# A seventh slot for the ring of values, pair 2's keys asked for after iteration 1's values, one product moved in the tail

### What is the reference?

```python
# x: (16, 64, 512), ctx: (16, 1601, 512), float32
h = layernorm(x)
q, k, v = h @ Wq.T + bq, ctx @ Wk.T + bk, ctx @ Wv.T + bv
x = x + softmax(q @ k.T / sqrt(512)) @ v            # cross attention, one head of 512
x = x + latent_attention(layernorm(x))              # 16 heads, causal over the 64 tokens
# bitlinear: ternary weights (mean-abs scale), activations rounded to 8 bits per token
x = x + bitlinear(gelu(bitlinear(layernorm(x), W1, b1)), W2, b2)   # 512 -> 2048 -> 512
```

### What was edited?

`VSLOTS` becomes 7. Six slots stay where they were, the seventh is the second half of `k_bd`, a tile that holds raw weights until the eighth of the `lat_units`, and from then on the keys of the latent attention and a row block in its first half. The first load of the new slot waits for those units. As the loads ahead run over `0..VSLOTS`, seven tiles of the next pair are now asked for ahead instead of six, and a later tile waits for the product seven tiles before it. In iteration 1, SyncE issues the loads of tiles 7 to 12 (and so waits for their slots) before the first two key chunks of pair 2; other iterations keep the order. In the tail the second of the four feed-forward products of the last but one pair goes ahead of the reciprocals and the mix on TensorE, and its eviction ahead of `mix_out` on VectorE.

```diff
-KSLOTS, VSLOTS = 4, 6
+KSLOTS, VSLOTS = 4, 7
@@
-        val_ring = sb("val_ring", [P, VSLOTS, PAIR, D])
+        val_ring = sb("val_ring", [P, VSLOTS - 1, PAIR, D])
@@
+        last_slot = k_bd[:, :, :, :].rearrange("p c g k -> p (c g k)")[:, 2 * D:4 * D].rearrange("p (b d) -> p b d", b=PAIR)
+        val_slots = [val_ring[:, n, :, :] for n in range(VSLOTS - 1)] + [last_slot]
@@ load_vals
                     if n >= VSLOTS:
                         sp.wait_ge(sem("pv"), n - VSLOTS + 1)
+                    elif n == VSLOTS - 1:
+                        sp.wait_ge(sem("unit"), 2 * KC)
                     r = P if t < FT else REM_LOAD
-                    to = val_ring[0:r, n % VSLOTS, :, :].rearrange("p b d -> p (b d)")
+                    to = val_slots[n % VSLOTS][0:r, :, :].rearrange("p b d -> p (b d)")
@@ SyncE's loop, iteration i
                 if i + 1 < NP:
                     load_x(i + 1)
+                if i == 1:
+                    load_vals(i, VSLOTS, NT)
+                if i + 1 < NP:
                     load_keys(i + 1, 0)
                     load_keys(i + 1, 1)
-                load_vals(i, VSLOTS, NT)
+                if i > 1:
+                    load_vals(i, VSLOTS, NT)
@@ values
-                                              val_ring[0:r, n % VSLOTS, b, :], start=(t == 0), stop=(t == NT - 1))
+                                              val_slots[n % VSLOTS][0:r, b, :], start=(t == 0), stop=(t == NT - 1))
@@ TensorE's tail
             f_hidden(ja, 0, HB_JA[0])
+            f_hidden(ja, 1, HB_JA[1])
             pe.wait_ge(sem("a_max"), k + 2)
             a_recips(k, banks[2])
             pe.wait_ge(sem("v_out"), k + 1)
             a_mix(k, banks[3])
-            f_hidden(ja, 1, HB_JA[1])
             f_hidden(ja, 2, HB_JA[2])
@@ VectorE's tail
             hidden_out(ja, 0, HB_JA[0])
+            hidden_out(ja, 1, HB_JA[1])
             mix_out(k, banks[3])
-            for n in range(1, 4):
+            for n in range(2, 4):
                 hidden_out(ja, n, HB_JA[n])
```

### What did one profiled run look like?

One profiled execution on the slowest core, in us unless ns is written; L12 is line 12 of the kernel. 1 busy time (PEld: TensorE's weight loads), 2 busy tenths in 40 slices (PEclk: granted clock), 3 DMA queues, 4 the chain that ended last, 5 costly groups with the idle time before them and its releaser, 6 DMA issues.

```text
span 555.1 us, 8734 instructions
## 1 busy us (share of the span) xinstructions
PE 529.8 (95%) x3474; PEld 272.3 (49%) x3474; DVE 347.8 (63%) x712; ACT 174.7 (31%) x420; POOL 40.0 (7%) x49
## 2 busy tenths in 40 slices
PE   9999998979999999999999999999999999989976
PEld 5765253516444644536453644555453644444544
DVE  5346972985796267744795169735784269528786
ACT  0142115231245212440344114431253114521444
POOL 0000110000100011000200011001100011001010
PEclk9999999989999999999999999999999999999999
DMA  7999999996657835783666655692667560420001
GB/s 301 418 416 409 341 421 415 414 341 249 238 181 262 311 106 195 254 300 140 249 241 233 269 178 178 246 349 82 216 236 275 223 226 12 171 83 0 22 0 39
DMA packets 30761, 128.18 MB, mean 231 GB/s; under 512 B 3969, under 2 KB 4609, under 8 KB 29057
## 3 DMA queue, kind: packets, MB, share of 16 engines
q1 hardware_dynamic: 29280, 126.40, 61.0%
q10 hardware_dynamic: 1440, 1.22, 0.7%
HBM read 125.51 MB, written 2.10 MB: 230 GB/s over the span
## 4 chain that ended last, share of the span: by engine, by line
PE 71%; DMA 14%; DVE 12%; SPq 1%; ACT 1%; issue 1%; POOL 0%; DVEq 0%; ACTq 0%
PE psum L361 24%; PE psum L392 11%; PE psum L405 10%; DMA val_ring<-in_vals 8%; PE psum L356 5%; PE psum L509 4%; PE psum L565 4%; DVE small L1086 3%; DMA b_row<-in_w 3%; PE psum L604 3%; DMA key_ring<-in_keys 2%; PE psum L412 2%; DVE f_arena L1098 2%; PE psum L558 2%; DVE f_arena L1099 2%; PE psum L521 1%
## 5 line engine op out<-in xcount | busy, mean ns | idle before, releaser
L405 PE MATMUL psum<-val_ring,p_t 128*64 128x512 f32 (+1 forms) x416 | 99.2, 611 | 10.4 <-DMA val_ring<-in_vals 10.3
L392 PE MATMUL psum<-key_ring,qk_t 128*64 128x400 f32 (+1 forms) x512 | 92.9, 505 | 1.8 <-DMA key_ring<-in_keys 1.8
L405 PEld LDWEIGHTS psum<-val_ring,p_t 128*64 128x64 f32 (+1 forms) x416 | 26.8, 138 | 73.2 <-issue 44.0
L392 PEld LDWEIGHTS psum<-key_ring,qk_t 128*64 128x64 f32 x512 | 34.2, 136 | 52.9 <-issue 50.1
L361 PE MATMUL psum<-wlat_t,x1n_t 128*128 128x512 f32 x128 | 57.7, 596 | 2.0 <-ACT x1n_t L814 1.9
L872 ACT ACTIVATE arena_a<-arena_a,small 128x64 f32<-128x64 f32 x112 | 37.2, 333 | 33.9 <-DVE small L1157 33.9
L307 POOL TENSOR_TENSOR small<-small 128x1 f32<-128x1 f32 x24 | 17.6, 733 | 418.5 <-DVE small L1016 418.5
L361 PE MATMUL psum<-w_raw,f_arena 128*128 128x512 fp8e4 x192 | 43.6, 380 | 0.0
L361 PEld LDWEIGHTS psum<-wlat_t,x1n_t 128*128 128x128 f32 x128 | 23.7, 190 | 27.5 <-issue 24.5
L814 ACT ACTIVATE x1n_t<-psum 128x512 f32<-128x512 f32 x15 | 8.9, 596 | 73.6 <-PE psum L356 73.6
L361 PEld LDWEIGHTS psum<-w_raw,f_arena 128*128 128x128 bf16 x192 | 18.3, 98 | 27.2 <-issue 7.5
(11 more groups left out here) (216 smaller groups left out, 737.1 us busy)
## 6 DMA issues: line engine op xcount, KB each, us to landing
val_ring<-in_vals SPq DMA_DIRECT2D x96, 512.0 KB, 6.3
key_ring<-in_keys SPq DMA_DIRECT2D x48, 800.0 KB, 6.9
key_ring<-in_keys SPq DMA_DIRECT2D x16, 802.0 KB, 6.3
f_arena<-in_w SPq DMA_DIRECT2D x4, 1024.0 KB, 17.0
val_ring<-in_vals SPq DMA_DIRECT2D x8, 320.0 KB, 5.0
f_arena<-in_fold SPq DMA_DIRECT2D x4, 512.0 KB, 5.3
x_in<-in_x SPq DMA_DIRECT2D x8, 256.0 KB, 2.5
w_raw<-in_w SPq DMA_DIRECT2D x2, 1024.0 KB, 19.1
```

Of the source, the lines that this page charges most:

```text
L392: mm = nc.tensor.matmul(bank[b * T:(b + 1) * T, 0:KEYS[c]], qk_t[:, 2 * h + kk, b * T:(b + 1) * T], key_unit(c, h)[:, kk, b, :], start=(h ...
L405: mm = nc.tensor.matmul(banks[0][b * T:(b + 1) * T, :], p_t[0:r, t, b * T:(b + 1) * T], val_ring[0:r, n % VSLOTS, b, :], start=(t == 0), s ...
```

### What were the times without the change?

| what | value |
|---|---|
| time, median of 3 runs | 556.2 us (554.13 to 557.58) |
| the profiled execution: its own time, its span | 557.04 us, 555.1 us |
| busy: TensorE, VectorE, ScalarE | 529.8, 347.8, 174.7 us |
| DMA, mean over the span | 231 GB/s |
| TensorE's waits on values, 50 to 84 us (iteration 0) | 1.1 us |
| 84 to 140 us (iteration 1) | 4.1 us, in 5 waits |
| five stretches from 140 to 445 us (iterations 2 to 6) | 0.4, 0.3, 0.4, 0.6, 0.9 us |
| 445 to 500 us (iteration 7) | 2.4 us, in 3 waits |
| DMA share and GB/s, 84 to 140 us | 0.91, 346 |
| DMA share and GB/s, 140 to 200 us | 0.63, 229 |

### What was expected?

The prediction took TensorE, busy 95% of the span, to set the end where the change acts. Gains of 2.0 + 1.0 + 2.6 + 1.2 + 0.6 = 7.4 us gave 548.8 us, range 545.5 to 552.5.

### Faster or slower?

Change in run time: -0.83%.

The kernel with the change took 551.87 us (548.19 to 555.28) against 556.2 us (552.81 to 560.66) before, the medians of 19 runs each. The ratio is 0.9917, with a 95% interval of 0.9893 to 0.9942, or 3.2 to 6.0 us of 556.2. Its profiled execution took 550.71 us and spans 548.8 us at a mean granted clock of 0.994 (before: 0.997).

The account below looks back on a forecast made before the run.

Parts of the forecast that it names:

- the terms for iterations 0 and 1: Gains forecast ahead of and in iteration 1: 1.0 us from a shorter wait for ScalarE's copy, 2.0 us from values in time.
- that for iterations 2 to 6: Value loads of iterations 2 to 6: tile 12 asked for 0.94 us sooner covers waits of 0.3 to 0.9; 2.6 us.
- Iteration 1: Turning of the attention's weights starts near 123.9 instead of 126.34, bounded by VectorE's normalisation: 2.4 us, of which 2.0 counted.
- the stretch of low clock: Iteration 1's value products: 12 products took 4.49 us at a low clock; this was to go with values in time.
- The rival named in the forecast: Iteration 1: TensorE, idle 4 us at one place, returns at a low clock for longer, and late keys collide with values: 557 us.
- the collision of keys and values: Iteration 1, part of the 557 us case: pair 2's late keys collide with pair 2's values.
- all five: Iteration 1: the five gaps in TensorE's work on value tiles go, as tiles asked for first land in time.
- The 1.0 us ahead of iteration 1: Iteration 0: SyncE passes the last tile some 5 us sooner, the second weight matrix lands earlier, ScalarE's 1.9 us wait shrinks: 1.0.
- Iteration 7: Value loads of iteration 7: asking one tile sooner saves 1.2 of the 2.4 us of waits on values.
- The tail's moved product: Tail: the moved product fills a gap and one VectorE pass goes into its 1.17 us of idle time; 0.6 us.

### Why was the prediction right in its range and too high in its gain?

The forecast was 548.8 us, 7.4 us less, with 545.5 to 552.5 as the range; measured were 551.87 us, 4.3 us less by the medians and 4.6 by the ratio of 0.9917. In a second set of runs (6 of the changed kernel, 11 of the one before) the ratio was 0.9895. The gain fell below 1% the first time and just above it the second, so a chance of 0.70 for over 1% was too much. That the sum came out in the range owes something to luck: the terms for iterations 0 and 1 were 2.3 us too high together, and that for iterations 2 to 6 was 1.45 too low.

**The main cause of the gain is the seventh slot, by the waits that it takes out of iterations 2 to 6.** The slot alone, with the old order of loads and the old tail, took 551.93 us, ratio 0.9917, the same ratio as the whole change. In all six traces with seven slots the five iterations took 302.2 us, against 306.25 before (4.05 us more) and 305.46 in the kernel with six slots and the new order alone (3.3 us more). The mechanism was forecast, since each tile is asked for one tile sooner.

**Its size was forecast as 2.6 us, the sum of the idle times in the rows, and it was 4.05.** With the change these iterations take 60.43 to 60.45 us each. Before, they took 61.08, 60.97, 61.35, 61.30 and 61.55, so the waits that the rows show as 0.42, 0.32, 0.44, 0.64 and 0.89 us went with 0.64, 0.53, 0.91, 0.86 and 1.11. Four of the five cost about 0.22 us more than the row says. A row's idle time starts at the end of the last product, and the next product would have started before that end: with the change, four value products take 1.03 us, but the next four start 0.85 us after them (180.66 and 181.51 in the trace), and behind a wait four products take 1.08. The iteration with 0.91 had a second loss that no row calls a wait: its 28 value products before the last tile took 0.24 us longer than those of iteration 2. TensorE's timeline before, iteration 2 and then iteration 4:

```profile
179.27 6.23 PE L405 MATMUL psum<-val_ring,p_t 128*64 128x512 f32 x28
...
301.32 6.47 PE L405 MATMUL psum<-val_ring,p_t 128*64 128x512 f32 x28
```

**Iteration 1 was forecast at 2.0 us, and gave 0.7.** The step that failed is the stretch of low clock, which was taken to go when the values come in time. It moved. Before, TensorE waited 2.1 us on a value tile and then ran value products at a low clock. With the change, VectorE's normalisation set the turning of the attention's weights, as forecast (123.46 us; forecast 123.9), so TensorE was free some 2 us too early, waited 2.07 us, and came back at half the clock. The same products then took 14.76 us up to pair 2's scores, against 13.12 before: of the 2.4 us that the step came sooner, beside an earlier start of the iteration by 0.5, 1.6 us went back. With the order of loads undone and the rest kept, the kernel took 551.15 us, ratio 0.9885, beside 552.24 and 0.9895 for the whole change: the new order bought no time that can be measured. By itself, in the kernel before, its ratio was 0.9982 (0.9947 to 1.0018). The rival named in the forecast, a low clock after the new wait, came true in kind, and its 557 us was far too dear; the collision of keys and values that it also named didn't hold up pair 2's scores, which followed at 138.22 us without a wait.

**Not all the waits on values in iteration 1 went either.** The forecast let all five go; three of 1.67 us in all stayed. They were not on the path, because VectorE ended later: in the chain that ended last, with the change, hardly anything but VectorE, with one short piece of GpSimd, stands from 102.9 us to the normalisation at 122.09. These are pieces of that chain (start us, us, what):

```profile
107.19 2.36 DVE x_odd L1256
...
110.90 2.35 DVE w_raw L1256
...
119.54 2.35 DVE w_raw L1256
...
122.09 1.24 DVE arena_a L1193
```

**The 1.0 us ahead of iteration 1 didn't come.** The forecast had SyncE get past iteration 0's values 5 us sooner, so that the second weight matrix lands sooner and a wait for ScalarE shrinks. SyncE did get past them sooner: it asked for the first two blocks of that matrix at 61.76 us and at 64.05 instead of 67.98 and 68.49. But ScalarE could start on the second of these blocks only at 83.67 instead of 84.18; the block landed 19.6 us after it was asked for instead of 15.7. The DMA engines were busy throughout (a share of about 1.0 in every stretch from 50 to 102 us), so asking earlier hardly made the data land earlier. Pair 1's latent product started at 86.24 to 86.86 us with seven slots, and at 86.48 with six slots and the new order, which is not at work by then. So the 0.5 us between the two profiles (87.10 and 86.59) is no effect of the change.

**Iteration 7 was forecast at 1.2 us; the mean over the six traces with seven slots is 1.0** (68.93 us against 69.91), and single ones lie between a loss of 0.2 and a gain of 1.7, with 0.8 to 2.4 us of waits on values left.

**The tail's moved product was forecast at 0.6 us and gave 0.5**: the stage takes 20.98 to 21.00 us in all five traces that have it, and 21.49 to 21.50 in the three without. Its idle time on VectorE fell from 1.17 to 0.88 us.

**The end of the tail makes the profile of before look better than it was.** There the last pair's 16 products of the first feed-forward layer took 3.61 us:

```profile
538.28 3.61 PE L361 MATMUL psum<-w_raw,key_ring 128*128 128x512 fp8e4 x16
```

In the profile of the change they took 4.54, and with the new order alone, whose tail is the old one, 5.30. All seven other traces show 19.0 to 19.7 us from the turn before them to the end, and only that of before 18.0. So the 1.1 us lost there are not the change's. In these seven the clock fell to 0.50 ahead of the 16 products or within them; the stretch took 18.99 to 19.21 us with the moved product and 19.58 to 19.67 without, so where the clock falls the moved product may be worth another 0.5 us.

**What stays open.** By the stages the change is worth 4.05 + 0.7 + 1.0 + 0.5 = 6.3 us, and the two comparisons of time say 4.6 and 5.8. The mean granted clock may be the difference: 0.9942 over 24 runs of the kernel before and 0.9921 over 25 runs of the changed one, which by (1 - clock) times the span is an estimated 1.1 us more lost with the change. Runs of equal clock point the same way: at 0.994 the kernel before took 557.1 us (9 runs) and the changed one 551.1 (10 runs), 6.0 us less, and at 0.990 to 0.991 it is 559.6 (4 runs) and 552.3 (10 runs), 7.3 us less. These runs come from more than one chip, so this is likely and not shown. With seven slots and the old order the mean was 0.9945 over 11 runs, and with six slots and the new order 0.9952 over 10, so the lost clock seems to come with the two together, but in which stretches isn't known. Why the clock falls behind one wait of about 2 us and holds behind another (a wait of 1.88 us ahead of the latent product left it at 1.00 before the change, and so did six waits of 3.8 us in all among the value products with the new order alone) wasn't settled.

### What carries over to other kernels?

One more slot in the ring paid here in every iteration in which the last tile came late, even by 0.3 us, and each such wait had cost about 0.2 us more than the idle time that the row shows. Before a load is moved forward, look at which engine would end next at the place that it holds up: here VectorE's and ScalarE's work stood half a microsecond apart, some 2 us behind the loads. And a wait that only changes its owner can take its stretch of low clock along, so price the work behind it at both speeds.

### What did the hardware show?

TensorE's granted clock fell to 0.50 from 124 to 126 us, that is to the lower of its two levels, 1.2 of 2.4 GHz, after TensorE had been idle for 2.07 us at one place and 1.67 us among the value products just before; eight turning products then took 1.94 us instead of 1.04. The Trainium skill says on the page "TensorE: Matmul & The Clock Gate", Part 1, under "What's actually happening", that the low rate is the resting state and that activity releases it. This trace agrees: 0.50 behind the idle time, 1.00 again from 128 us on, TensorE having worked without a gap since 123.46. What had not been expected is how steady the place was: near 116 us in all three traces with the old order, and behind the wait for VectorE in both of the whole change.
